# Decoder layer on one core: the order of POOL, VectorE and ScalarE steps around the second half, and the last token tile computed in quarters

**Profiler page.** The page is one execution under the profiler, slowest core; times in us unless marked ns, Lnnn a source line. Parts: engine busy times, 40 slices in busy tenths (PEclk is TensorE's granted clock), DMA queues, the critical chain, the costliest instruction groups (busy, mean ns, idle before and its releaser), DMA issues.

```text
span 724.3 us, 11766 instructions
## 1 busy us (share of the span) xinstructions
PE 705.1 (97%) x3477; PEld 527.6 (73%) x3484; DVE 472.0 (65%) x831; ACT 425.9 (59%) x919; POOL 280.0 (39%) x206
## 2 busy tenths in 40 slices
PE   6999999999999999999999999999999998999996
PEld 5778668668677686686776776857767776888884
DVE  5887567466575584574675755567678798765564
ACT  4458668677686685686766866863655682311111
POOL 5573250170162152143134158735734834211111
PEclk9999999999999999999999999999999999999999
DMA  8667436426436336335444377827733421331101
GB/s 287 177 189 222 115 83 197 122 75 210 109 84 196 92 104 193 92 109 148 134 118 103 92 229 197 257 90 231 249 107 126 155 80 60 129 103 58 59 29 59
DMA packets 55732, 98.97 MB, mean 137 GB/s; under 512 B 10896, under 2 KB 21392, under 8 KB 54800
## 3 DMA queue, kind: packets, MB, share of 16 engines
q1 hardware_dynamic: 55408, 98.13, 44.6%
q10 hardware_dynamic: 288, 0.39, 0.2%
HBM read 56.41 MB, written 16.65 MB: 101 GB/s over the span
## 4 chain that ended last, share of the span: by engine, by line
PE 71%; issue 15%; DVE 6%; POOL 3%; ACT 3%; SPq 1%; DMA 1%; POOLq 0%; DVEq 0%; ACTq 0%
PE bank L469 43%; PE bank L595 8%; PE bank L565 8%; PE bank L609 8%; POOL xb L1205 2%; PE bank L720 1%; PE bank L521 1%; DVE st L1459 1%; DMA w_raw<-in_wqkv 1%; DVE quant L1491 1%; POOL mv L1186 1%; DVE wb_lo L1517 1%; DVE x1s L1506 1%; SPq L232 1%; SPq L227 1%
## 5 line engine op out<-in xcount | busy, mean ns | idle before, releaser
L863 ACT ACTIVATE probs<-bank 128x512 f32<-128x512 f32 x256 | 152.3, 598 | 117.9 <-PE bank L595 115.0
L1385 DVE TENSOR_REDUCE m_col<-bank 128x1 f32<-128x512 f32 x256 | 172.7, 687 | 74.9 <-PE bank L565 74.2
L868 ACT ACTIVATE bank<-bank,m_col 128x512 f32<-128x512 f32 x256 | 169.4, 662 | 19.6 <-DVE m_col L1385 18.0
L469 PE MATMUL bank<-big_hi,w_hi 128*128 128x512 f32 x384 | 157.0, 409 | 5.8 <-DVE big_lo L1280 5.5
L469 PE MATMUL bank<-big_lo,w_hi 128*128 128x512 f32 x384 | 152.7, 398 | 0.0
L469 PE MATMUL bank<-big_hi,w_lo 128*128 128x512 f32 x384 | 151.4, 394 | 0.0
L565 PE MATMUL bank<-kp,qp 96*128 96x512 f32 x256 | 101.5, 397 | 0.7 <-ACT bank L868 0.7
L595 PE MATMUL bank<-qp,kp 98*128 98x512 f32 x256 | 101.0, 398 | 0.0
L469 PEld LDWEIGHTS bank<-big_hi,w_hi 128*128 128x128 f32 x384 | 73.4, 191 | 25.0 <-DVE big_lo L1280 5.9
L469 PEld LDWEIGHTS bank<-big_hi,w_lo 128*128 128x128 f32 x384 | 73.0, 190 | 17.1
L469 PEld LDWEIGHTS bank<-big_lo,w_hi 128*128 128x128 f32 x384 | 73.7, 192 | 14.8
(11 more groups left out here) (139 smaller groups left out, 1106.5 us busy)
## 6 DMA issues: line engine op xcount, KB each, us to landing
w_raw<-in_wqkv SPq DMA_DIRECT2D x7, 1536.0 KB, 7.3
c_raw<-in_ctx SPq DMA_DIRECT2D x16, 512.0 KB, 4.0
qp<-q_hi SPq DMA_DIRECT2D x128, 64.0 KB, 2.0
kp<-k_hi SPq DMA_DIRECT2D x124, 64.0 KB, 2.0
big_raw<-in_xT SPq DMA_DIRECT2D x16, 256.0 KB, 6.0
qp<-q_lo SPq DMA_DIRECT2D x64, 64.0 KB, 2.0
c_scratch<-c_q SPq DMA_DIRECT2D x16, 256.0 KB, 2.2
r_all<-r_scratch SPq DMA_DIRECT2D x64, 64.0 KB, 2.0
```

What stands on the lines that cost most here:

```text
L469: mm = nc.tensor.matmul(dst, lhs[a], rhs[b], start=(k == 0 and n == 0) if first is None else False, stop=(k == last_k and n == 2))
L863: nc.scalar.activation(probs[:, j, t, :], bank(ST0 + i % 2), ACT.Exp).then_inc(sem["exp_ok"], 1)
L868: nc.scalar.activation(bank(max_bank(s, n)), bank(max_bank(s, n)), ACT.Exp, bias=m_col[:, n:n + 1], accum_out=l_col[:, 1 - par, n:n + 1]). ...
L1385: nc.vector.reduce_max(m_col[:, n:n + 1], bank(max_bank(s, n)), AX, negate=True).then_inc(sem["rowmax"], 1)
```

**Timings so far.**

- time, median of 3 runs: 728.29 us (725.28 to 728.97)
- the profiled execution, its own time: 726.08 us
- its span in the trace: 724.3 us
- granted clock of TensorE, mean: 0.995
- busy: TensorE, VectorE, ScalarE, POOL: 705.1, 472.0, 425.9, 280.0 us
- chain that ended last: PE 71%, issue 15%, DVE 6%, POOL 3%, ACT 3%

**Task.**

```python
def _layernorm(x, eps=1e-05):
    m = jnp.mean(x, axis=-1, keepdims=True); v = jnp.var(x, axis=-1, keepdims=True)
    return (x - m) / jnp.sqrt(v + eps)

# 1: self attention, 32 heads of 32
qkv = x @ qkvw + qkvb
...
probs = softmax(einsum('bhqd,bhkd->bhqk', q, k) * scale)
x = _layernorm(x + (merge(einsum('bhqk,bhkd->bhqd', probs, v)) @ ow + ob))

# 2: product with ctx (2 x 1024 x 1024), both sides quantised to 0..255 and back
q = clip(round(x / s + z), 0, 255);  fake_quant(x) = (q - z) * s
x = _layernorm(x + matmul(fake_quant(x), fake_quant(ctx)))

# 3: base weights and the best 2 of 8 experts of rank 16
probs = softmax(x @ W_router.T);  topk_probs, topk_idx = top_k(probs, 2), normalised
h = einsum('nd,erd->ner', x, A);  hw = h * combine[:, :, None]
out = x @ W_base.T + b_base + einsum('ner,eor->no', hw, B) * 2
x = _layernorm(x + out)
```

**Patch.**

- POOL: `rstd2(2)` goes ahead of `residual(6)`; `add_correction(4)` goes ahead of `rstd1(5)`; `residual(7)` waits until VectorE has done `quantise` for tile 5; `rstd2(5)` goes behind `add_bias(0)`. In the last pair of tiles the bias sum of tile 7 waits for the split of tile 6's expert weights (`hwtlo_ok`) and is put ahead of the reciprocal root of tile 6.
- VectorE: the even slices 2, 4 and 6 of the second half of the base weights are split in a row, with `split_hw(0)` behind them, and the sum and statistics of tile 5's product follow.
- ScalarE: `scale_product(1)` goes ahead of `centre_c1(3)`.
- TensorE: ahead of `transpose_c1(7)` there is a new wait for `hwtlo_ok` of tile 0. For the last tile the second half of 512 columns becomes two quarters of 256 columns in banks 5 and 6, each with its own expert product. VectorE sums and takes statistics of each quarter by itself. The last scale is divided as 384 columns on ScalarE and 640 on VectorE, where it was 512 and 512.

```diff
@@ -125,6 +125,7 @@
         banks = [es.enter_context(nc.psum_tensor(f"bank{i}", [P, 512], f32)) for i in range(8)]
         PROJ0, PROJ1, ST0, CTX = 0, 1, 4, 6
         MAX = (2, 3, 7)
+        LAST_ACT = 384
 
 
         def rows_bank(s):
@@ -453,8 +454,7 @@
                 load_x2(2 * i + 1, 1)
                 store(2 * i - 1, 1)
             store(NT - 2, 0)
-            for half, done in ((1, "o_second"), (0, "o_first")):
-                cols = slice(half * 512, (half + 1) * 512)
+            for done, cols in (("o_second", slice(LAST_ACT, H)), ("o_first", slice(0, LAST_ACT))):
                 sp.wait_ge(sem[done], 1)
                 sp.dma_start(out[(NB * S - P):NB * S, cols], r3[:, 1, cols]).then_inc(by_parity["o_out"][1], 16)
             for q in range(2):
@@ -746,7 +746,7 @@
                     mm = nc.tensor.matmul(banks[hidden_bank][:, 0:ER + NE], x2T[:, k, :], art_sb[:, k, :], start=(k == 0), stop=(k == KT - 1))
                 mm.then_inc(sem["h_mm"], 1)
 
-            def base(n, par, h, more=True):
+            def base(n, par, h):
                 if h == 0:
                     pe.wait_ge(sem["xtlo_ok"], n + 1)
 
@@ -755,12 +755,23 @@
                     elif n == 1:
                         pe.wait_ge(sem["r1_ok"], NT)
                 for k in range(KT):
-                    if not more and k == 2:
-                        experts(n, par, (0,))
                     if isinstance(n, int) and n == 0:
                         pe.wait_ge(sem["wb_lo_odd" if k % 2 else "wb_lo_even"], h * KT // 2 + k // 2 + 1)
                     split_mm(bank(base_banks[par][h]), (x2T_hi[par][:, k, :], x2T_lo[par][:, k, :]),
                              (wb_hi[h][:, k], wb_lo[h][:, k]), k, -1)
+
+            def last_quarters(n, par):
+                for q in range(2):
+                    dst = banks[x2_banks[q]][:, 0:256]
+                    cols = slice(q * 256, (q + 1) * 256)
+                    bt_cols = slice(512 + q * 256, 768 + q * 256)
+                    for k in range(KT):
+                        if q == 0 and k == 4:
+                            experts(n, par, (0,))
+                        split_mm(dst, (x2T_hi[par][:, k, :], x2T_lo[par][:, k, :]),
+                                 (wb_hi[1][:, k, cols], wb_lo[1][:, k, cols]), k, -1)
+                    mm = split_mm(dst, (hwT_hi[:, :], hwT_lo[:, :]), (bt_hi[:, bt_cols], bt_lo[:, bt_cols]), 0, 0, first=False)
+                    mm.then_inc(sem["c_mm" if q else "c_half"], 1)
 
             def transpose_hw(n):
                 pe.wait_ge(sem["hw_ok"], n + 1)
@@ -788,11 +799,15 @@
                 if more:
                     transpose_x2(n + 1, 1 - par, i + par)
                 transpose_hw(n)
-                base(n, par, 1, more)
+                if not more:
+                    last_quarters(n, par)
+                    return
+                base(n, par, 1)
                 if isinstance(n, int) and n == 0:
+                    pe.wait_ge(sem["hwtlo_ok"], 1)
                     transpose_c1(NT - 1)
                     hidden(1)
-                experts(n, par, (0, 1) if more else (1,))
+                experts(n, par)
                 if isinstance(n, int) and n == 0:
                     context_product(NT - 1)
 
@@ -998,9 +1013,9 @@
             scale_product(0)
             copy_c1T(2)
             normalise_x1(3)
+            scale_product(1)
             centre_c1(3)
             normalise_x2(0)
-            scale_product(1)
             normalise_x2(1)
             copy_c1T(3)
             split_cx(6)
@@ -1052,7 +1067,7 @@
                     normalise_out(n, par)
                     return
                 act.wait_ge(sem["nm3"], n + 1)
-                nc.scalar.activation(r3[:, par, 0:512], r3[:, par, 0:512], ACT.Identity, scale=mv[:, 0, 2:3], bias=mv[:, 0, 3:4]).then_inc(sem["o_first"], 1)
+                nc.scalar.activation(r3[:, par, 0:LAST_ACT], r3[:, par, 0:LAST_ACT], ACT.Identity, scale=mv[:, 0, 2:3], bias=mv[:, 0, 3:4]).then_inc(sem["o_first"], 1)
 
             with act.Fori(1, NT // 2 - 1) as i:
                 last_step(2 * i, 0, True)
@@ -1228,11 +1243,12 @@
             add_correction(3)
             rstd2(1)
             rstd1(4)
+            rstd2(2)
             residual(6)
-            rstd2(2)
+            add_correction(4)
             rstd1(5)
+            pool.wait_ge(sem["qp2"], 6)
             residual(7)
-            add_correction(4)
             add_correction(5)
             rstd2(3)
             for k in range(1, KT, 2):
@@ -1245,20 +1261,25 @@
             split_wb(1, 3)
             split_wb(1, 5)
             split_wb(1, 7)
-            rstd2(5)
             pool.wait_ge(sem["bt_in"], 32)
             add_bias(0, 0, 0)
+            rstd2(5)
             add_correction(7)
             add_bias(1, 1, 0)
             rstd("ve3", "rstd3", 1, 0)
             rstd2(6)
             rstd2(7)
             rstd("ve3", "rstd3", 2, 0)
-            with pool.Fori(1, NT // 2) as i:
+            with pool.Fori(1, NT // 2 - 1) as i:
                 add_bias(2 * i, 0, i)
                 rstd("ve3", "rstd3", 2 * i + 1, 0)
                 add_bias(2 * i + 1, 1, i)
                 rstd("ve3", "rstd3", 2 * i + 2, 0)
+            add_bias(NT - 2, 0, NT // 2 - 1)
+            pool.wait_ge(sem["hwtlo_ok"], NT - 1)
+            add_bias(NT - 1, 1, NT // 2 - 1)
+            rstd("ve3", "rstd3", NT - 1, 0)
+            rstd("ve3", "rstd3", NT, 0)
 
 
         @block.vector
@@ -1639,13 +1660,13 @@
             route(0)
             split_wb(1, 0)
             quantise(7)
+            split_wb(1, 2)
+            split_wb(1, 4)
+            split_wb(1, 6)
+            split_hw(0)
             add_product(5)
-            split_wb(1, 2)
             product_stats(5)
             second_mean(5)
-            split_wb(1, 4)
-            split_hw(0)
-            split_wb(1, 6)
             row_correction(7)
             split_x2T(1, 1)
             add_product(6)
@@ -1675,17 +1696,24 @@
                 dve.wait_ge(sem["xb_ok"], n + 1)
                 dve.wait_ge(by_parity["o_out"][par], 16 * i)
                 dve.wait_ge(sem["o_ok"], n)
-                for h in range(2):
-                    cols = slice(h * 512, (h + 1) * 512)
-                    dve.wait_ge(sem["c_mm" if h else "c_half"], n + 1 if h else 1)
-                    nc.vector.tensor_tensor(r3[:, par, cols], bank(base_banks[par][h]), xb[:, par, cols], ALU.add).then_inc(sem["r3_ok" if h else "r3_half"], 1)
-                    dve.wait_ge(sem["r3_ok" if h else "r3_half"], n + 1 if h else 1)
-                    last = nc.vector.bn_stats(st[:, 0, h, :], r3[:, par, cols])
+                parts = st[:].rearrange("p q a b -> p (q a) b")
+                for part, (lo, hi) in enumerate(((0, 512), (512, 768), (768, 1024))):
+                    if part < 2:
+                        dve.wait_ge(sem["c_half"], part + 1)
+                    else:
+                        dve.wait_ge(sem["c_mm"], n + 1)
+                    source = bank(x2_banks[part - 1], 0, 256) if part else bank(base_banks[par][0])
+                    nc.vector.tensor_tensor(r3[:, par, lo:hi], source, xb[:, par, lo:hi], ALU.add).then_inc(sem["r3_half"], 1)
+                    dve.wait_ge(sem["r3_half"], part + 1)
+                    last = nc.vector.bn_stats(parts[:, part, :], r3[:, par, lo:hi])
                 last.then_inc(sem["st3"], 1)
-                aggregate(0, n + 1, "st3", "mv3", "ve3")
+                wait_alone(dve, sem["st3"], n + 1)
+                nc.vector.bn_aggr(mv[:, 0, 0:2], parts[:, 0:3, :].rearrange("p a b -> p (a b)")).then_inc(sem["mv3"], 1)
+                dve.wait_ge(sem["mv3"], n + 1)
+                nc.vector.tensor_scalar(mv[:, 0, 1:2], mv[:, 0, 1:2], EPS, None, ALU.add).then_inc(sem["ve3"], 1)
                 minus_mean(0, n + 1, "rstd3", "nm3")
                 dve.wait_ge(sem["nm3"], n + 1)
-                nc.vector.tensor_scalar(r3[:, par, 512:1024], r3[:, par, 512:1024], mv[:, 0, 2:3], mv[:, 0, 3:4], ALU.mult, ALU.add).then_inc(sem["o_second"], 1)
+                nc.vector.tensor_scalar(r3[:, par, LAST_ACT:H], r3[:, par, LAST_ACT:H], mv[:, 0, 2:3], mv[:, 0, 3:4], ALU.mult, ALU.add).then_inc(sem["o_second"], 1)
 
 
             route(1)
```

**After the run.** The edit hardly moved the run time (-0.43%).

| | before | after |
|---|---|---|
| time, median of 14 runs each | 725.62 us (724.62 to 728.97) | 723.17 us (722.8 to 724.4) |
| ratio after to before | | 0.9957, 95% interval 0.9947 to 0.9968 |
| span of the profiled execution | 724.3 us | 721.9 us |
| busy: TensorE, VectorE, ScalarE, POOL | 705.1, 472.0, 425.9, 280.0 us | 705.7, 467.1, 426.1, 279.4 us |
| chain that ended last | PE 71%, issue 15%, DVE 6% | PE 86%, issue 5%, DVE 3% |

The gain is clear of noise, but small: 2.4 us by the medians and by the two spans, 3.1 us by the ratio. The median of the kernel before came out at 725.62 us over more runs, against 728.29 us in the first three, so the predicted time of 723.3 us was met with half of the gain that was predicted.

The account below looks back on a forecast made before the run. TensorE, busy nearly all the time, was taken as the bound; 2.5 + 1.5 + 1.0 + 0.9 + 0.8 = 6.7 us, less 1.7 us, left 5.0 us gained: 723.3 us, range 720.8 to 726.4.

Parts of the forecast that it names:

- the 35 us that the prediction called nearly full: VectorE from 590 to 625 us, claimed nearly full: a reason why not all of the summed gain stays.
- The wait for the weight slice, 2.5 us: TensorE's largest second-half wait, for an even base-weight slice; split behind the quantisation, it should be ready and save 2.5 us.
- the half clock, 1.5 us: Behind the slice wait TensorE ran about 3 us at half clock; that loss, near 1.5 us, goes too.
- the strongest way to the other side: POOL's bias sum of tile 0 still holds VectorE's slices; wait and low clock stay, giving 726.8 us.
- the tail's 0.8 us: Last tile: hw wait of about 0.6 us goes, quarters save 0.7 us, cost some 0.4 and 0.1 us; 0.8 us gained.
- one small wait of 0.9 or 1.0 us: In the strongest opposing case, the one small TensorE wait still gained besides the tail.
- What is taken off again: TensorE reaches tile 2's base product 1 to 2.5 us before its transposed input is split; 1.7 us taken off.
- The scaling moved forward: ScalarE's scaling, moved forward, should take away a TensorE wait of 1.0 us.
- the residual sum moved back: POOL's later residual sum, which had stretched a quantisation, should take away a TensorE wait of 0.9 us.
- The quarters: Last tile: halving last sum and statistics saves 0.7 us, costs some 0.4 us in shorter matmuls, 0.1 us in uneven scale.

Follow-up runs that it names:

- the early part alone: Kernel before with only ScalarE's scale_product(1) ahead of centre_c1(3) and POOL's rstd2(2), residual(6), add_correction(4), residual(7) in the new order: 724.79 us against 726.02 us, ratio 0.9984.

**Why the prediction held in its range, and which steps of it failed.**

**The main cause of the measured outcome.** The kernel got only 2.4 us faster by the medians (ratio 0.9957), since the 4.2 us that TensorE wins at the weight slices are given back in full within 20 us: in that stretch VectorE's list of steps, with the short waits for POOL and ScalarE in it, sets the time. With the reordered slices alone the kernel took 726.19 us against 726.02 us, ratio 1.0003 (0.9988 to 1.0019). With three of VectorE's statistics steps left out of the changed kernel (1.9 us) it took 721.86 us, with three added 725.33 us: the two differ by 3.5 us, and VectorE's way to tile 2 by 3.55 us, one for one. Tile 2's hw, the input of its expert product, is where the two engines meet: VectorE makes it and TensorE transposes it. What stayed of the change in the profiled executions is VectorE's own lead of 2.06 us from the earlier steps, less 0.41 us that VectorE's way to tile 2 became longer (43.07 to 43.48 us); with the 0.19 us by which TensorE had been behind VectorE there, that is 1.84 us; and 0.56 us in the last tile. The sum is 2.4 us, as the spans say, 724.3 to 721.9 us. These are differences of single executions: in the six kernels with the early reordering VectorE began hw of tile 0 at 588.03 to 589.34 us, in the two without at 591.40 and 591.63 us, so the lead of 2.06 us is known to within about 1 us.

**What bounds the kernel.** The prediction said that TensorE does, since it is busy nearly all the time (97% of the span), so that its waits can be gained. That step failed between 590 and 634 us. There TensorE, with its 2.5 us wait and about 3 us at half clock, came to the transpose of tile 2's hw only 0.19 us after VectorE could give it: VectorE began hw at 634.47 us, TensorE its transpose at 635.00 us, and 0.34 us lie between the two when TensorE waits. So the trace of before already held the bound: as long as VectorE took 43 us from tile 0's hw to tile 2's, 0.19 us was all that the slices could bring, not 4. VectorE need not be busy all the time for that. It was busy 35.86 of 43.07 us, 29 of the 35 us that the prediction called nearly full; five waits for POOL's reciprocal root (3.3 us) and one for ScalarE's copy of tile 2's transposed input (1.8 us) made up most of the rest, and none was for TensorE.

**The wait for the weight slice, 2.5 us, and the half clock, 1.5 us.** Both were predicted to go, and they went. TensorE gained 4.2 us there, so the half clock had cost some 1.7 us. The slices were ready in time although POOL's bias sum (2.83 us) ran beside them and three of them took 5.18 us, so the strongest way to the other side, that POOL still holds them up, did not come. (It was priced at 726.8 us; the tail's 0.8 us and one small wait of 0.9 or 1.0 us off 728.29 us make 726.6 or 726.5 us.)

**What is taken off again.** The prediction took off 1.7 us, by an estimate of how early TensorE would be at the base product of tile 2. This is the term that was mis-sized: TensorE lost 4.4 us, 2.4 us in a new wait for the split of tile 1's hw and most of the rest in a second stretch at half clock. In the profiled executions the terms were 4.2 us at the slices, 2.0 us ahead of them and 0.6 us in the last tile, 6.8 us where 6.7 us were predicted, less 4.4 us where 1.7 us were. The kind of loss was right, the size and the place were not. The split stood behind the sum and the statistics of tile 7's product in VectorE's list, one step of TensorE earlier than the one that the prediction looked at. Nor did another order undo the loss: with VectorE's splits of tile 1's hw and tile 2's input ahead of those sums, and ScalarE's copy of that input moved forward too, TensorE next waited 2.4 us for hw of tile 2, and the kernel took 721.67 us, where an end of all loss would have given 718.8 us. What it did gain on the changed kernel, 1.5 us by the medians, is about the 1.8 us that VectorE no longer waited for ScalarE's copy.

**The scaling moved forward and the residual sum moved back, 1.0 and 0.9 us.** Both waits of TensorE, for ScalarE's scaled product and behind POOL's residual sum, went, and TensorE was 2.04 us ahead behind them. Here is the second of them, in the timeline of before, POOL's residual sum beside the quantisation:

```profile
545.98 2.39 POOL L1181 TENSOR_TENSOR xres<-xres,ob_sb 128x1024 f32<-128x1024 f32 x1 [3.74 <-DMA xres<-in_x]
...
546.36 2.56 DVE L1491 TENSOR_SCALAR quant<-quant 128x1024 f32<-128x1024 f32 x1
...
548.95 1.15 ACT L938 ACTIVATE c<-quant,consts 128x1024 bf16<-128x1024 f32 x1 [3.32 <-DVE quant L1491]
```

and after, where POOL's sum starts at 546.27 us, behind it:

```profile
545.21 0.68 DVE L1512 TENSOR_SCALAR quant<-quant 128x1024 f32<-128x1024 f32 x1
...
545.93 1.15 ACT L953 ACTIVATE c<-quant,consts 128x1024 bf16<-128x1024 f32 x1 [1.44 <-DVE quant L1512]
```

The same quantisation took 2.56 us beside POOL and 0.68 us without it; beside POOL, whose sum had begun first, it ended at 548.92 us, 0.55 us behind POOL's end at 548.37 us. The Trainium skill, page "SBUF — State Buffer", section "SBUF: two separate sides", says that VectorE, in a step in a 2-port mode or with two inputs in SBUF, and GpSimd take one shared pair of ports as an exclusive lock: whichever starts first has it for the whole instruction, and the other is fully blocked. The trace agrees in the main: the quantisation ended only once POOL's sum was over, though 0.55 us behind it is a little less than the 0.68 us that it takes alone; in which mode it ran no row shows. These 2 us were kept since they moved VectorE's list as well as TensorE. Alone, this part gave 1.2 us (724.79 against 726.02 us, ratio 0.9984); in its profiled execution the wait for the slice, which stays there, was followed by nearly 7 us at half clock, and VectorE then waited 2.0 us for TensorE, so that its way to tile 2's hw took 45.18 us in place of 43.07 us. So the early part and the slices help each other: with the slices in time TensorE has room, VectorE never waited for it there, and a stretch at half clock cost nothing (from the transposes of tile 2's input to that of its hw 20.40 us with some 3 us at half clock in the changed kernel, and 20.40 us with none in the kernel with the slices alone). This rests on one trace of each. Why the times spread less after, 722.8 to 724.4 us against 724.62 to 728.97 us before, stays open: with the slices alone they still spread from 723.62 to 727.61 us.

**The last tile, 0.8 us.** It gave 0.56 us, and nearly all of it came from moving POOL's bias sum, which no longer holds the cast of the last routing (1.63 to 0.17 us), so that TensorE no longer waits 0.53 us for hw. The quarters were predicted to save 0.7 us in sum and statistics and to cost 0.5 us. They gave nothing: from the transpose of hw to the end the kernel took 13.80 us before, 13.76 us with quarters, and 13.79 us with the halves put back. A sum and a statistics step over 256 columns took 0.42 and 0.43 us, not half of 0.69, so from the last sum to the store it took 3.02 us in place of 3.44 us, 0.42 us less. The way from hw to the last sum grew by 0.31 us, from 7.20 to 7.51 us, with the shorter matmuls.

**The predicted time.** 723.3 us was met by 723.17 us partly by luck: the gain was predicted as 5.0 us from 728.29 us, and measured as 2.4 us from 725.62 us. By its ratio of 0.9957 the change lies within 0.5%, which the prediction gave one chance in four; it had given 0.72 to more.

**What to carry to other kernels.**

A wait that is taken from the busiest engine is worth only as much as that engine is behind the next thing it needs. Before counting it, follow each engine's list 20 or 30 us further and compare when the other engine delivers with when the busy one asks: here 0.2 us, told by two rows of the kernel before. An engine can set the time with a share of busy time of 65% over the kernel and 83% in the stretch, as VectorE here: what counts is its whole way from one delivery to the next, the waits for small answers of other engines included. Take some work from it or add some, and see whether the time follows; and look for such waits in its list, as taking one of 1.8 us out gave 1.5 us here.

**What the runs showed of the hardware.**

- The half clock did not follow the wait in every case. Behind waits of 2.4 to 2.5 us the granted clock fell to half of 2.4 GHz for some 3 us in the kernel before, the kernel after and the one with the last tile in halves again, for nearly 7 us with the early part alone, and not at all with the slices alone and with tile 2's splits and copy moved forward, one profiled execution each. Behind a wait of 4.2 us, with VectorE given more to do, it was again some 3 us. The Trainium skill, page "TensorE: Matmul & The Clock Gate", section "What's actually happening", says that how many matmuls run slow varies from run to run of one kernel; the stretches here, of different kernels, differ too. A loss at half clock is not to be booked as a fixed price of a wait.
- In the last tile matmuls over 256 columns started 0.120 us apart and matmuls over 512 columns 0.227 us, each with its own weight load, so twice as many at half the width took some 6% longer.
- A cast of 128x2 values by VectorE took 0.17 us, and 1.43 to 1.63 us beside a sum of POOL.
- Sums and statistics of VectorE over 512 columns took 0.69 us, over 256 columns 0.42 and 0.43 us.
